# A batched matrix logarithm: two intermediate matrices handed over in halves, and one of the iterates made symmetric half as often

## The chip, the cores and the metric

The kernel runs on one core of a Trainium2 chip. The metric is the time of one execution on the device in microseconds (us). The core has five engines with their own instruction streams, which are ordered among each other only by semaphores: TensorE (PE, with its weight loads as PEld), VectorE (DVE), ScalarE (ACT), GpSimd (POOL) and SyncE (SP, which issues the DMAs here).

## The reference

The input x has 512 images of 16 channels, each a 64x64 matrix. Four layers follow each other, every one of the form x + layer(groupnorm(x)). The first is the one that the change touches:

```python
w_sm = sparsemax(weights)
logs = _sym_matfunc(x, lambda w: jnp.log(jnp.maximum(w, EPS)))   # eigh, log of eigenvalues, back
mixed = jnp.einsum('ic,bcmn->bimn', w_sm, logs)
return _sym_matfunc(mixed, jnp.exp)
```

The other three (a mix of channels in a ring with a leaky threshold and a min-max scaling, and two 3x3 circular convolutions) come after it and are left alone by the change.

## The kernel before, in words

The stages run one behind the other: the group statistics, the matrix logarithm (`spectral_log`), the mix of channels, the matrix exponential (`spectral_exp`) and the three other layers (`conv_layers`).

`spectral_log` finds no eigenvalues. It brings each matrix to a symmetric X and applies 16 polynomial steps to it (a Newton-like iteration for the sign, in which S gathers the logarithm). One step computes, with constants h, d, weight and c of that step:

- Y = X X on PE, into the PSUM tile ps; then G = h I + Y on DVE (L543)
- GG = G G on PE, into pg; then V = d I + GG on DVE (L547)
- XV = X V on PE, into ps; then the next X = c XV on ACT (L515)
- S gathers weight times GG on DVE (L553) and plus or minus G on POOL (L392), in two tiles that change places from step to step.

In every fourth step (`SYM = 4`), X is made symmetric: ACT holds XV times 0.5 c in a tile of its own (L513), PE computes VX = V X into pg as well, and DVE adds 0.5 c VX to the held half and so makes the next X (L560).

A lot is 2 images of 16 channels, 32 matrices, laid out as 128 partitions by 1024 columns: two matrices are stacked on the partitions, and the columns are 2 images by 8 pairs by 64. In PSUM a lot's product fills two banks of 512 columns. Two lots (l = 0 and 1) run in turns: on each engine lot 0's instruction comes first and lot 1's behind it. A group is these two lots, and there are 128 groups. A product is 64 matmuls of 64x64 (`crossed_product`), 8 column blocks j by 2 images by 2 halves of the partitions; before its first matmul stands an empty instruction that takes the wait. Its last matmul adds one to the lot's `product_ready`.

The order of the work is written out by hand. On PE a step is Y0 Y1, GG0 GG1, XV0 XV1, and then the loop's branch; on DVE it is G0 G1, V0 V1, S0 S1, and in a symmetrising step X0 X1 behind them. The semaphores g_ready, v_ready and x_ready (one per lot) say that G, V and X are written; each counts up by one per step, and PE's waits name the count as an expression in the loops' variables. At the end of a group come the sign's last product and the load of the next group's matrices, which ACT has brought to scale during the steps (L504, two instructions a step).

`spectral_exp` has the same kinds of instruction in a smaller size: its products consist of 32 matmuls, and its DVE instructions (L901 to L913) take 128x512 from PSUM, as two pieces of 256 columns in two banks.

Of the kernel before, what the change touches and what calls it, by code (L numbers as in the profile page):

```python
# [7 lines left out]
ALU = mybir.AluOpType  # L8
# [7 lines left out]
CG = C // 2  # L16
LOT = 2
W = LOT * CG * N
LOTS = 2
BANK = 512  # L20
# [48 lines left out]
def build(nc, x, w_mix, w_ring, bias_ring, w_conv2, w_conv3, out):  # L69
    B = x.shape[0]  # L70
    stats = nc.dram_tensor("stats", (B, 2 * CG), F32).ap()
    logs = nc.dram_tensor("logs", (B, C, N, N), F32).ap()
    mixed = nc.dram_tensor("mixed", (B, C, N, N), F32).ap()
    x1 = nc.dram_tensor("x1", (B, P, BLOCKS * N), F32).ap()
    group_statistics(nc, x, stats)
# [8 lines left out]
    return t.rearrange("b (g c) h w -> b (c h) g w", c=2)  # L84


def lot_product(pe, psum, lhsT, rhs):

    pe.nop(nofuse=True)
    for window in range(LOT):
        for j in range(CG):
            for half in range(2):
                b = (window + half) % LOT
                rows = slice(half * HALF, half * HALF + HALF)
                cols = slice(b * BANK + j * N, b * BANK + j * N + N)
                last = pe.matmul(psum[rows, cols], lhsT[rows, cols], rhs[rows, cols], start=True, stop=True)
    return last


def crossed_product(pe, psum, lhsT, rhs):

    pe.nop(nofuse=True)
    for j in range(CG):
        for b in range(LOT):
            for half in range(2):  # L110
                rows = slice(half * HALF, half * HALF + HALF)
                to = half ^ b
                there = slice(to * HALF, to * HALF + HALF)
                cols = slice(b * BANK + j * N, b * BANK + j * N + N)
                last = pe.matmul(psum[there, cols], lhsT[rows, cols], rhs[rows, cols], start=True, stop=True)  # L115
    return last
# [176 lines left out]
def spectral_log(nc, x, stats, logs):  # L293

    B = x.shape[0]
    GROUPS = B // (LOT * LOTS)
    STEPS = len(Plan.LOG_STEPS)  # L300
    LOG_EPS = math.log(LOG_FLOOR)
    SYM = 4
    rows, _, constant = square_plan()
    x_v, logs_v = lot_view(x), lot_view(logs)

    with ExitStack() as ctx:
# [9 lines left out]
        ident = sb("log_ident", [P, W])  # L316
# [5 lines left out]
        X = sb("log_X", [P, LOTS, W])  # L322
        G = sb("log_G", [P, LOTS, W])
        V = sb("log_V", [P, LOTS, W])
# [5 lines left out]
        ps = [ctx.enter_context(nc.psum_tensor(f"log_ps{i}", [P, W], F32)) for i in range(LOTS)]  # L330
        pg = [ctx.enter_context(nc.psum_tensor(f"log_pg{i}", [P, W], F32)) for i in range(LOTS)]
# [6 lines left out]
        product_ready = sems("log_product")  # L338
        g_ready = sems("log_g_ready")
        v_ready = sems("log_v_ready")  # L340
# [9 lines left out]
        block = ctx.enter_context(nc.Block())  # L350

        CONSTS = 2
        XS = STEPS + 1


# [20 lines left out]
        @block.gpsimd  # L376
        def _(pool):
            build_identity(pool, ident, const_step, ident_ready)
            pool.wait_ge(ident_ready, 1)
            pool.tensor_scalar(half_constant[:, :], ident[:, :], 0.5 * constant, None, ALU.mult).then_inc(consts, 1)  # L380
            pool.tensor_scalar(floor[:, :], ident[:, :], LOG_EPS, None, ALU.mult).then_inc(consts, 1)  # L381
            for l in range(LOTS):
                pool.memset(credit[:, l:l + 1], 0.0).then_inc(stored[l], 1)
            pool.wait_ge(consts, CONSTS)

            def step(g, k):
                to = S[(k + 1) % 2]
                for l in range(LOTS):
                    pool.wait_ge(g_ready[l], g * STEPS + k + 1)
                    if k > 0:  # L390
                        pool.wait_ge(v_summed[l], g * STEPS + k)
                    pool.tensor_tensor(to[:, l, :], half_constant[:, :] if k == 0 else to[:, l, :], G[:, l, :],  # L392
                                       ALU.add if rows[k][3] else ALU.subtract).then_inc(g_summed[l], 1)

            def end(g):
                for l in range(LOTS):
                    pool.wait_ge(l_ready[l], g + 1)
                    pool.tensor_tensor(S[0][:, l, :], V[:, l, :], floor[:, :], ALU.add).then_inc(lf_ready[l], 1)

            with pool.Fori(0, GROUPS) as g:  # L400
                for k in range(STEPS):
                    step(g, k)
                end(g)
# [49 lines left out]
        @block.tensor  # L453
        def _(pe):
            pe.wait_ge(ident_ready, 1)

            def transpose(g, l):
                pe.wait_ge(xs_ready[l], g + 1)
                lot_product(pe, ps[l], xs[:, l], ident).then_inc(product_ready[l], 1)

            def steps(g):
                with pe.Fori(0, STEPS // SYM) as q:
                    with pe.Fori(0, SYM) as j:
                        for l in range(LOTS):
                            pe.wait_ge(x_ready[l], g * XS + q * SYM + j + 1)
                            crossed_product(pe, ps[l], X[:, l], X[:, l]).then_inc(product_ready[l], 1)
                        for l in range(LOTS):
                            pe.wait_ge(g_ready[l], g * STEPS + q * SYM + j + 1)
                            crossed_product(pe, pg[l], G[:, l], G[:, l]).then_inc(product_ready[l], 1)
                        for l in range(LOTS):  # L470
                            pe.wait_ge(v_ready[l], g * STEPS + q * SYM + j + 1)
                            crossed_product(pe, ps[l], X[:, l], V[:, l]).then_inc(product_ready[l], 1)
                    for l in range(LOTS):
                        pe.wait_ge(v_summed[l], g * STEPS + q * SYM + SYM)
                        crossed_product(pe, pg[l], V[:, l], X[:, l]).then_inc(product_ready[l], 1)

            def end(g, more):
                if more:
                    for l in range(LOTS):
                        pe.wait_ge(x_ready[l], g * XS + XS)  # L480
                        transpose(g + 1, l)
                for l in range(LOTS):
                    pe.wait_ge(x_ready[l], g * XS + XS)
                    pe.wait_ge(l_ready[l], g + 1)
                    lot_product(pe, pg[l], X[:, l], V[:, l]).then_inc(product_ready[l], 1)

            for l in range(LOTS):
                transpose(0, l)
            with pe.Fori(0, GROUPS - 1) as g:
                steps(g)  # L490
                end(g, True)
            steps(GROUPS - 1)
            end(GROUPS - 1, False)

# [34 lines left out]
        def _(dve):  # L529
# [7 lines left out]
            def step(g, k):  # L537
                h, d, _, _, weight = rows[k]
                for l in range(LOTS):
                    dve.wait_ge(product_ready[l], count_y(g, k))  # L540
                    if k > 0:
                        dve.wait_ge(g_summed[l], g * STEPS + k)
                    nc.vector.scalar_tensor_tensor(G[:, l, :], ident[:, :], h, ps[l][:, :],  # L543
                                                   ALU.mult, ALU.add).then_inc(g_ready[l], 1)
                for l in range(LOTS):
                    dve.wait_ge(product_ready[l], count_gg(g, k))
                    nc.vector.scalar_tensor_tensor(V[:, l, :], ident[:, :], d, pg[l][:, :],  # L547
                                                   ALU.mult, ALU.add).then_inc(v_ready[l], 1)
                to = S[k % 2]
                for l in range(LOTS):  # L550
                    if k > 0:
                        dve.wait_ge(g_summed[l], g * STEPS + k)
                    nc.vector.scalar_tensor_tensor(to[:, l, :], pg[l][:, :], weight,  # L553
                                                   half_constant[:, :] if k == 0 else to[:, l, :],
                                                   ALU.mult, ALU.add).then_inc(v_summed[l], 1)
                if k % SYM == SYM - 1:
                    for l in range(LOTS):
                        dve.wait_ge(product_ready[l], count_vx(g, k))
                        dve.wait_ge(xv_held[l], g * (STEPS // SYM) + k // SYM + 1)
                        nc.vector.scalar_tensor_tensor(X[:, l, :], pg[l][:, :], 0.5 * rows[k][2], XV[:, l, :],  # L560
                                                       ALU.mult, ALU.add).then_inc(x_ready[l], 1)
# [963 lines left out]
```

## Time and profile before

| | |
|---|---|
| median of 3 runs | 27,791.17 us (27,782.34 to 27,796.05) |
| profiled execution | 27,786.92 us, its span 27,785.0 us |
| mean granted TensorE clock | 0.981 |
| DMA, over the span | 48 GB/s |

The profile is one execution, recorded instruction by instruction. Busy time is the sum of an engine's instructions; the idle time before an instruction is put down to what released it. In a timeline, neighbouring instructions of one kind are drawn together, with their count and the time from the first's start to the last's end. DVE starts an instruction shortly before the one in front of it has ended, so two of them last less than twice as long as one.

### The profile page before, as it was taken

The numbers are of one execution on the slowest core, as the hardware profiler recorded it, in microseconds if no ns is written. First come the engines' busy times: TensorE is split into PE (matmuls) and PEld (weight loads), VectorE is DVE, ScalarE is ACT, GpSimd is POOL, SyncE is SP. The second block draws the span as 40 slices with busy tenths as digits, with TensorE's granted clock in tenths as the row PEclk, the third lists the DMA queues.
The fourth block names the chain that finished last, engine by engine and source line by source line (L and its number), as shares of the span: only waits on it lengthen the run. The fifth ranks groups of instructions, "written<-read, shape, count | busy, mean of one in ns | idle before, by whom it ended". The sixth has DMA issues, their size and how long they took to land. (4 is left out here: it accounts for less than half of the span.)

```text
span 27785.0 us, 2162331 instructions
## 1 busy us (share of the span) xinstructions
PE 23793.0 (86%) x1020938; PEld 19134.4 (69%) x1020938; DVE 21803.4 (78%) x24054; ACT 8297.3 (30%) x12290; POOL 12096.8 (44%) x7491
## 2 busy tenths in 40 slices
PE   4888888888888888888888888887799989999998
PEld 3888888888888888888888888884588833333333
DVE  8888888888888888888888888884466655555555
ACT  1222223222222223222222223221233333333333
POOL 2555555555555555555555555551255510000000
PEclk9999999999999999999999999998999999999999
DMA  5000000000000000000000000005888722211221
GB/s 204 18 17 19 19 19 15 19 19 19 18 17 19 19 19 15 19 19 19 17 17 19 19 19 15 19 19 231 246 163 163 163 52 50 48 48 48 49 50 46
DMA packets 3411801, 1414.71 MB, mean 51 GB/s; under 512 B 3288544, under 2 KB 3288864, under 8 KB 3387168
## 3 DMA queue, kind: packets, MB, share of 16 engines
q1 hardware_dynamic: 3411744, 1413.99, 20.2%
q8 instruction: 32, 0.52, 0.0%
q14 instruction: 25, 0.20, 0.0%
HBM read 809.67 MB, written 536.90 MB: 48 GB/s over the span
## 5 line engine op out<-in xcount | busy, mean ns | idle before, releaser
L392 POOL TENSOR_TENSOR log_S<-log_S,log_G 128x1024 f32<-128x1024 f32 x3840 | 9039.8, 2376 | 6985.8 <-DVE log_G L543 6985.8
L515 ACT ACTIVATE log_X<-log_ps 128x1024 f32<-128x1024 f32 x3072 | 3147.8, 1025 | 10472.2 <-PE log_ps L115 10314.8
L115 PE MATMUL log_pg<-log_G 64*64 64x64 f32 x262144 | 4766.8, 223 | 1252.6 <-DVE log_G L543 1251.8
L543 DVE SCALAR_TENSOR_TENSOR log_G<-log_ident,log_ps 128x1024 f32<-128x1024 f32 x4096 | 4817.0, 1217 | 1046.7 <-PE log_ps L115 1046.7
L115 PEld LDWEIGHTS log_pg<-log_G 64*64 64x64 f32 x262144 | 4385.3, 137 | 1630.2 <-issue 1474.0
L547 DVE SCALAR_TENSOR_TENSOR log_V<-log_ident,log_pg 128x1024 f32<-128x1024 f32 x4096 | 4827.5, 1219 | 543.4 <-PE log_pg L115 543.4
L115 PE MATMUL log_ps<-log_V,log_X 64*64 64x64 f32 x262144 | 4736.8, 222 | 589.3 <-DVE log_V L547 586.7
L115 PEld LDWEIGHTS log_ps<-log_V,log_X 64*64 64x64 f32 x262144 | 4359.3, 136 | 960.4 <-issue 805.9
L115 PE MATMUL log_ps<-log_X 64*64 64x64 f32 x262144 | 4463.4, 221 | 612.9 <-ACT log_X L515 370.4
L115 PEld LDWEIGHTS log_ps<-log_X 64*64 64x64 f32 x262144 | 4199.1, 134 | 877.2 <-issue 831.6
L553 DVE SCALAR_TENSOR_TENSOR log_S<-log_pg,log_S 128x1024 f32<-128x1024 f32 x3840 | 4510.0, 1216 | 0.0
L1194 PE MATMUL net_ps<-net_PAD,net_main 128*128 128x512 f32 x6144 | 3016.5, 634 | 292.1 <-POOL net_PAD L1097 292.1
L1194 PEld LDWEIGHTS net_ps<-net_PAD,net_main 128*128 128x128 f32 x6144 | 1137.5, 196 | 1912.4 <-issue 1566.0
L1091 POOL COPY net_PAD<-net_PAD 128x16 f32<-128x16 f32 x512 | 109.8, 215 | 4903.7 <-ACT net_PAD L1240 4903.6
L513 ACT ACTIVATE log_XV<-log_ps 128x1024 f32<-128x1024 f32 x1024 | 1049.2, 1025 | 2611.4 <-PE log_ps L115 2557.0
L504 ACT ACTIVATE log_xs<-log_xin,log_stat 128x64 f32<-128x64 f32 x4096 | 1553.8, 429 | 13.4 <-POOL log_floor L381 13.4
L1202 PE MATMUL net_ps<-net_PAD,net_circ 32*32 32x512 f32 x12288 | 1454.0, 602 | 0.0
L560 DVE SCALAR_TENSOR_TENSOR log_X<-log_pg,log_XV 128x1024 f32<-128x1024 f32 x1024 | 1206.3, 1220 | 221.9 <-PE log_pg L115 221.9
L892 ACT ACTIVATE exp_E<-exp_ps 128x512 f32<-128x512 f32 x1536 | 834.2, 601 | 1651.3 <-PE exp_ps L151 1651.0
L1366 DVE TENSOR_TENSOR net_X<-net_ps,net_X 128x1024 f32<-128x1024 f32 x256 | 313.6, 1225 | 1232.6 <-PE net_ps L1194 1232.6
L151 PE MATMUL exp_ps<-exp_E 64*64 64x64 f32 x65536 | 1161.2, 221 | 68.4 <-issue 54.1
L151 PEld LDWEIGHTS exp_ps<-exp_E 64*64 64x64 f32 x65536 | 1101.5, 134 | 115.7 <-issue 110.0
(158 smaller groups left out, 20168.2 us busy)
## 6 DMA issues: line engine op xcount, KB each, us to landing
stat_X<-in_x SPq DMA_DIRECT2D x64, 2048.0 KB, 10.7
log_xin<-in_x SPq DMA_DIRECT2D x512, 256.0 KB, 3.2
logs<-log_F SPq DMA_DIRECT2D x512, 256.0 KB, 3.4
mix_src<-logs SPq DMA_DIRECT2D x64, 2048.0 KB, 12.9
mixed<-mix_dst SPq DMA_DIRECT2D x64, 2048.0 KB, 7.3
exp_M<-mixed SPq DMA_DIRECT2D x512, 256.0 KB, 4.5
exp_XR<-in_x SPq DMA_DIRECT2D x512, 256.0 KB, 4.1
x<-exp_OUT SPq DMA_DIRECT2D x512, 256.0 KB, 4.1
```

What stands on the lines that cost most here:

```text
L115: last = pe.matmul(psum[there, cols], lhsT[rows, cols], rhs[rows, cols], start=True, stop=True)
L151: last = pe.matmul(psum[there, out], lhsT[rows, cols], rhs[rows, cols], start=True, stop=True)
L392: pool.tensor_tensor(to[:, l, :], half_constant[:, :] if k == 0 else to[:, l, :], G[:, l, :], ALU.add if rows[k][3] else ALU.subtract).the ...
L504: ins = nc.scalar.activation(xs[:, l, cols], xin[:, l, cols], ACT.Identity, bias=stat[:, l, b, CG + j:CG + j + 1], scale=stat[:, l, b, j:j ...
L513: nc.scalar.mul(XV[:, l, :], ps[l][:, :], 0.5 * rows[k][2]).then_inc(xv_held[l], 1)
L515: nc.scalar.mul(X[:, l, :], ps[l][:, :], rows[k][2]).then_inc(x_ready[l], 1)
L543: nc.vector.scalar_tensor_tensor(G[:, l, :], ident[:, :], h, ps[l][:, :], ALU.mult, ALU.add).then_inc(g_ready[l], 1)
L547: nc.vector.scalar_tensor_tensor(V[:, l, :], ident[:, :], d, pg[l][:, :], ALU.mult, ALU.add).then_inc(v_ready[l], 1)
L553: nc.vector.scalar_tensor_tensor(to[:, l, :], pg[l][:, :], weight, half_constant[:, :] if k == 0 else to[:, l, :], ALU.mult, ALU.add).then ...
L560: nc.vector.scalar_tensor_tensor(X[:, l, :], pg[l][:, :], 0.5 * rows[k][2], XV[:, l, :], ALU.mult, ALU.add).then_inc(x_ready[l], 1)
L1194: last = pe.matmul(outs[r], main[r][:, j - 1, dx, :], pads[r][:, 1:1 + BLOCKS, dx:dx + N], start=(dx == 0), stop=(dx == TAPS - 1))
L1202: pe.matmul(outs[r][there], circ[rows, j - 1, dx, there], pads[r][rows, first:first + BLOCKS, dx:dx + N], start=False, stop=False)
```

## The change

It has two parts, both in `spectral_log`.

G and V are written by DVE in two instructions each: the first takes the first 256 columns of both images, the second the other 256. Each adds one to g_ready or v_ready. PE's products GG and XV are issued in two parts (column blocks 0 to 3 and 4 to 7), and each part has a wait of its own; Y and VX are issued in two parts too, without a second wait. POOL waits for both halves of G. The products still add to `product_ready` once, with their last matmul.

`SYM` is 8 in place of 4, so that X is made symmetric in 2 of the 16 steps and not in 4.

```diff
+def halves_of(t, part):
+    return t.rearrange("p (b n) -> p b n", b=LOT)[:, :, part * BANK // 2:(part + 1) * BANK // 2]

-def crossed_product(pe, psum, lhsT, rhs):
+def crossed_product(pe, psum, lhsT, rhs, part):
     pe.nop(nofuse=True)
-    for j in range(CG):
+    for j in range(part * CG // 2, (part + 1) * CG // 2):
...
-    SYM = 4
+    SYM = 8
...
+        PARTS = 2
...
-                    pool.wait_ge(g_ready[l], g * STEPS + k + 1)
+                    pool.wait_ge(g_ready[l], PARTS * (g * STEPS + k + 1))
...
-                            crossed_product(pe, ps[l], X[:, l], X[:, l]).then_inc(product_ready[l], 1)
+                            crossed_product(pe, ps[l], X[:, l], X[:, l], 0)
+                            crossed_product(pe, ps[l], X[:, l], X[:, l], 1).then_inc(product_ready[l], 1)
                         for l in range(LOTS):
-                            pe.wait_ge(g_ready[l], g * STEPS + q * SYM + j + 1)
-                            crossed_product(pe, pg[l], G[:, l], G[:, l]).then_inc(product_ready[l], 1)
+                            pe.wait_ge(g_ready[l], PARTS * (g * STEPS + q * SYM + j) + 1)
+                            crossed_product(pe, pg[l], G[:, l], G[:, l], 0)
+                            pe.wait_ge(g_ready[l], PARTS * (g * STEPS + q * SYM + j) + 2)
+                            crossed_product(pe, pg[l], G[:, l], G[:, l], 1).then_inc(product_ready[l], 1)
... (X V in the same way, with v_ready; V X as X X)
-                    nc.vector.scalar_tensor_tensor(G[:, l, :], ident[:, :], h, ps[l][:, :],
-                                                   ALU.mult, ALU.add).then_inc(g_ready[l], 1)
+                    for part in range(PARTS):
+                        nc.vector.scalar_tensor_tensor(halves_of(G[:, l, :], part), halves_of(ident[:, :], part), h,
+                                                       halves_of(ps[l][:, :], part),
+                                                       ALU.mult, ALU.add).then_inc(g_ready[l], 1)
... (V in the same way, from pg)
```

## Rows read from the trace of the kernel before

**Rows 1.** The page: busy time, share of the span and instructions of each engine

```profile
PE 23793.0 (86%) x1020938; PEld 19134.4 (69%) x1020938; DVE 21803.4 (78%) x24054; ACT 8297.3 (30%) x12290; POOL 12096.8 (44%) x7491
```

**Rows 2.** The page's costliest groups: count | busy us, mean ns | idle before, releaser

```profile
L515 ACT ACTIVATE log_X<-log_ps 128x1024 f32<-128x1024 f32 x3072 | 3147.8, 1025 | 10472.2 <-PE log_ps L115 10314.8
...
L543 DVE SCALAR_TENSOR_TENSOR log_G<-log_ident,log_ps 128x1024 f32<-128x1024 f32 x4096 | 4817.0, 1217 | 1046.7 <-PE log_ps L115 1046.7
...
L547 DVE SCALAR_TENSOR_TENSOR log_V<-log_ident,log_pg 128x1024 f32<-128x1024 f32 x4096 | 4827.5, 1219 | 543.4 <-PE log_pg L115 543.4
...
L553 DVE SCALAR_TENSOR_TENSOR log_S<-log_pg,log_S 128x1024 f32<-128x1024 f32 x3840 | 4510.0, 1216 | 0.0
...
L560 DVE SCALAR_TENSOR_TENSOR log_X<-log_pg,log_XV 128x1024 f32<-128x1024 f32 x1024 | 1206.3, 1220 | 221.9 <-PE log_pg L115 221.9
```

**Rows 3.** Timeline, DVE: start us, us, instruction, count [idle before, releaser]

```profile
12006.72 2.34 DVE L543 SCALAR_TENSOR_TENSOR log_G<-log_ident,log_ps 128x1024 f32<-128x1024 f32 x2
...
12015.38 2.35 DVE L543 SCALAR_TENSOR_TENSOR log_G<-log_ident,log_ps 128x1024 f32<-128x1024 f32 x2 [0.60 <-PE log_ps L115]
12017.97 2.35 DVE L547 SCALAR_TENSOR_TENSOR log_V<-log_ident,log_pg 128x1024 f32<-128x1024 f32 x2 [0.24 <-PE log_pg L115]
...
12023.18 2.35 DVE L543 SCALAR_TENSOR_TENSOR log_G<-log_ident,log_ps 128x1024 f32<-128x1024 f32 x2 [0.59 <-PE log_ps L115]
...
12152.55 2.34 DVE L543 SCALAR_TENSOR_TENSOR log_G<-log_ident,log_ps 128x1024 f32<-128x1024 f32 x2
```

**Rows 4.** Timeline, PE, the same stretch

```profile
12008.08 3.16 PE L115 MATMUL log_pg<-log_G 64*64 64x64 f32 x128 [2.23 <-DVE log_G L543]
...
12016.75 2.29 PE L115 MATMUL log_pg<-log_G 64*64 64x64 f32 x128 [0.54 <-DVE log_G L543]
12019.33 2.29 PE L115 MATMUL log_ps<-log_V,log_X 64*64 64x64 f32 x128 [0.30 <-DVE log_V L547]
12021.87 2.14 PE L115 MATMUL log_ps<-log_X 64*64 64x64 f32 x128 [0.25 <-ACT log_X L515]
```

**Rows 5.** Timeline, PE, cut so that lot 0's product stands alone

```profile
12021.87 1.16 PE L115 MATMUL log_ps<-log_X 64*64 64x64 f32 x64 [0.25 <-ACT log_X L515]
```

**Rows 6.** Timeline, ACT and POOL, the same step

```profile
12020.55 2.15 ACT L515 ACTIVATE log_X<-log_ps 128x1024 f32<-128x1024 f32 x2 [5.00 <-PE log_ps L115]
...
12016.68 4.72 POOL L392 TENSOR_TENSOR log_S<-log_S,log_G 128x1024 f32<-128x1024 f32 x2 [3.97 <-DVE log_G L543]
```

**Rows 7.** Timeline, DVE, a symmetrising step and the start of the next

```profile
12031.02 2.35 DVE L543 SCALAR_TENSOR_TENSOR log_G<-log_ident,log_ps 128x1024 f32<-128x1024 f32 x2 [0.64 <-PE log_ps L115]
...
12035.88 2.35 DVE L553 SCALAR_TENSOR_TENSOR log_S<-log_pg,log_S 128x1024 f32<-128x1024 f32 x2
12038.66 2.36 DVE L560 SCALAR_TENSOR_TENSOR log_X<-log_pg,log_XV 128x1024 f32<-128x1024 f32 x2 [0.43 <-PE log_pg L115]
12041.33 2.35 DVE L543 SCALAR_TENSOR_TENSOR log_G<-log_ident,log_ps 128x1024 f32<-128x1024 f32 x2 [0.32 <-PE log_ps L115]
```

**Rows 8.** Timeline, DVE, the exponential's instructions of 128x512

```profile
20597.45 0.68 DVE L904 SCALAR_TENSOR_TENSOR exp_R<-exp_ps,exp_R 128x512 f32<-128x512 f32 x1
20598.04 0.68 DVE L901 SCALAR_TENSOR_TENSOR exp_H<-exp_ps,exp_b 128x512 f32<-128x512 f32 x1
...
20600.44 2.47 DVE L908 SCALAR_TENSOR_TENSOR exp_C<-exp_ps,exp_c 128x512 f32<-128x512 f32 x4
```

**Rows 9.** Timeline, PE, the exponential's products of 32 matmuls

```profile
20600.67 0.69 PE L151 MATMUL exp_ps<-exp_H,exp_U 64*64 64x64 f32 x32 [0.50 <-DVE exp_R L904]
...
20608.64 2.21 PE L151 MATMUL exp_ps<-exp_E 64*64 64x64 f32 x128 [0.20 <-issue]
```

**Rows 10.** Stretches: us, busy of PE, PEld, DVE, ACT, POOL, granted clock, DMA, GB/s

```profile
12008.10:12010.90 2.80, 2.80 (x125) 2.80 (x128) 2.18 (x2) 0.00 (x0) 2.80 (x2) 0.62 0.97 216
12015.40:12022.80 7.40, 6.31 (x372) 5.84 (x367) 6.95 (x6) 2.30 (x4) 4.72 (x2) 1.00 0.00 0
```

**Rows 11.** Timeline, PE's weight loads, the head of a Y pair

```profile
12021.84 2.03 PEld L115 LDWEIGHTS log_ps<-log_X 64*64 64x64 f32 x128 [0.35 <-issue]
```

More of the change, by code:

```diff
@@ L465, in steps @@
                             pe.wait_ge(x_ready[l], g * XS + q * SYM + j + 1)
-                            crossed_product(pe, ps[l], X[:, l], X[:, l]).then_inc(product_ready[l], 1)
+                            crossed_product(pe, ps[l], X[:, l], X[:, l], 0)
+                            crossed_product(pe, ps[l], X[:, l], X[:, l], 1).then_inc(product_ready[l], 1)
                         for l in range(LOTS):
-                            pe.wait_ge(g_ready[l], g * STEPS + q * SYM + j + 1)
-                            crossed_product(pe, pg[l], G[:, l], G[:, l]).then_inc(product_ready[l], 1)
+                            pe.wait_ge(g_ready[l], PARTS * (g * STEPS + q * SYM + j) + 1)
+                            crossed_product(pe, pg[l], G[:, l], G[:, l], 0)
+                            pe.wait_ge(g_ready[l], PARTS * (g * STEPS + q * SYM + j) + 2)
+                            crossed_product(pe, pg[l], G[:, l], G[:, l], 1).then_inc(product_ready[l], 1)
                         for l in range(LOTS):
-                            pe.wait_ge(v_ready[l], g * STEPS + q * SYM + j + 1)
-                            crossed_product(pe, ps[l], X[:, l], V[:, l]).then_inc(product_ready[l], 1)
+                            pe.wait_ge(v_ready[l], PARTS * (g * STEPS + q * SYM + j) + 1)
+                            crossed_product(pe, ps[l], X[:, l], V[:, l], 0)
+                            pe.wait_ge(v_ready[l], PARTS * (g * STEPS + q * SYM + j) + 2)
+                            crossed_product(pe, ps[l], X[:, l], V[:, l], 1).then_inc(product_ready[l], 1)
                     for l in range(LOTS):
                         pe.wait_ge(v_summed[l], g * STEPS + q * SYM + SYM)
-                        crossed_product(pe, pg[l], V[:, l], X[:, l]).then_inc(product_ready[l], 1)
+                        crossed_product(pe, pg[l], V[:, l], X[:, l], 0)
+                        crossed_product(pe, pg[l], V[:, l], X[:, l], 1).then_inc(product_ready[l], 1)
             def end(g, more):
@@ L542, in step @@
                         dve.wait_ge(g_summed[l], g * STEPS + k)
-                    nc.vector.scalar_tensor_tensor(G[:, l, :], ident[:, :], h, ps[l][:, :],
-                                                   ALU.mult, ALU.add).then_inc(g_ready[l], 1)
+                    for part in range(PARTS):
+                        nc.vector.scalar_tensor_tensor(halves_of(G[:, l, :], part), halves_of(ident[:, :], part), h,
+                                                       halves_of(ps[l][:, :], part),
+                                                       ALU.mult, ALU.add).then_inc(g_ready[l], 1)
                 for l in range(LOTS):
                     dve.wait_ge(product_ready[l], count_gg(g, k))
-                    nc.vector.scalar_tensor_tensor(V[:, l, :], ident[:, :], d, pg[l][:, :],
-                                                   ALU.mult, ALU.add).then_inc(v_ready[l], 1)
+                    for part in range(PARTS):
+                        nc.vector.scalar_tensor_tensor(halves_of(V[:, l, :], part), halves_of(ident[:, :], part), d,
+                                                       halves_of(pg[l][:, :], part),
+                                                       ALU.mult, ALU.add).then_inc(v_ready[l], 1)
                 to = S[k % 2]
```

## The prediction

> **What bounds the kernel now.** The page's busy line comes first: PE is busy for 86% of the span, DVE for 78%, POOL for 44% and ACT for 30% [rows 1]. No engine is full, so the limit has to be found in the stage that the change touches. The costliest lines say which stage it is: log_G, log_V and log_S together hold over 14 ms of DVE, and DVE's idle time before log_G (1046.7 us), log_V (543.4 us) and log_X (221.9 us) is nearly always ended by PE [rows 2]. The timeline of one step then shows a loop. DVE's log_G rows begin at 12015.38 and 12023.18, so an ordinary step lasts 7.80 us; in it DVE stands idle only before G (0.59) and V (0.24) [rows 3]; S follows V without a gap [rows 7]. PE runs three pairs of products, with a gap before each pair [rows 4].
>
> I follow one turn of the loop, with rows 3 and 4. G starts at 15.38, and V starts at 17.97 (2.59 later), when lot 0's GG product, which had to wait for the whole of G0, is through. The second V ends at 17.97 + 2.35 = 20.32. PE's last XV product ends at 19.33 + 2.29 = 21.62, so it takes 0.14 to hand over and 1.16 to run; 1.16 is one product of 64 matmuls [rows 5]. PE then stands for 0.25 around its loop's end, and Y0 runs from 21.87 to 23.03; G starts 0.15 later. Together 2.59 + 2.35 + 0.14 + 1.16 + 0.25 + 1.16 + 0.15 = 7.80. ACT's copy of X (it starts at 20.55 [rows 6], and the first of the two, 1.02 long [rows 2], ends at 21.57) is inside the loop, but PE's last XV product and its loop's end come later than it.
>
> A symmetrising step is longer: G at 12031.02, next G at 12041.33, 10.31 us [rows 7]. It adds the VX pair on PE, two more DVE operations (2.36) and their waits.
>
> **Part one: halves.** Four DVE instructions of 128x1024 per step become eight of 128x512. The trace of before has no such log_G, but it has 128x512 instructions with the same operands (PSUM and a constant in, SBUF out, two pieces of 256 in different banks): exp_H and exp_R start 0.59 apart, four of exp_C take 2.47, and one lasts 0.68, so the starts lie (2.47 - 0.68) / 3 = 0.597 apart [rows 8]. The large ones start 1.13 apart (2.35 for two, less 1.22). Two halves therefore hold DVE for 1.19 in place of 1.13, and four pairs add about 0.25 to a step. Bounds for the start distance of a half: 0.57 (half of 1.13) if there were no fixed part, 0.68 if the halves did not overlap at all. I take 0.597, the nearest row.
>
> PE now has two waits in each GG and XV product, and an extra empty instruction in the middle of each Y product. The exponential has products of 32 matmuls one behind the other: 128 matmuls in four products take 2.21, and the Y pair with two products takes 2.14, so two more boundaries cost 0.07, 0.035 each [rows 4, 9]. I take 0.04 for a boundary whose data is there, and the 0.14 of the hand-over where PE really waits. Bounds: 0, and 0.25, the gap at PE's loop end [rows 4], if the register arithmetic of the new waits is not hidden. In the code the four waits for g and v in a step ask for one value now and for two values after, and no gap but those at the heads of the pairs is seen in the rows; so I leave the arithmetic at nothing.
>
> Queued behind a second-half wait on PE stand that half's 32 matmuls and then the other lot's product, and behind XV1's the next step's Y pair; DVE waits for the first and ACT and DVE for the others, so a late second half delays all of them by as much.
>
> The new turn of the loop, in the same terms:
> - G start to V start. G0's first half is ready after 0.68, its second after 0.597 + 0.68 = 1.28; with 0.14 and a half product of 0.69 (32 matmuls [rows 9]) GG0 ends at 2.11, 0.4 sooner than now. But DVE is then still busy with G1: it is free after 4 x 0.597 = 2.39. DVE itself sets V's start: 2.39 for 2.59.
> - V start to the end of V1's second half: 3 x 0.597 + 0.68 = 2.47 (now 2.35).
> - Hand-over 0.14, then only half a product is left: 0.69 for 1.16.
> - PE's loop end 0.25, Y0 with its middle boundary 1.16 + 0.04, hand-over to DVE 0.15.
>
> The sum is 2.39 + 2.47 + 0.14 + 0.69 + 0.25 + 1.20 + 0.15 = 7.29; I use 7.30, which is 0.50 less than now. Next behind the loop is DVE: 8 x 0.597 + 2 x 1.13 = 7.04 of 7.30, so only 0.26 is left to gain there. What hides the rest: GG's second halves lie behind DVE's work on G1 with 0.2 to spare; the X copy on ACT ends at 2.39 + 2.11 + 0.06 + 1.02 = 5.58 (0.06 is its start behind XV0), and Y starts at 5.94, so 0.2 is to spare after a hand-over; if that cover were gone, ACT would set the loop and each 0.1 would cost 180 us. POOL now waits for the second half, 0.06 later than for the whole; its two sums take 4.72 of the step [rows 6] and nothing waits for them before the next one. Semaphore traffic on SP's and ACT's side is unchanged.
>
> **Part two: symmetric in every eighth step.** Of 16 steps in a group, the fourth and the twelfth become ordinary: 10.31 becomes 7.30, 3.01 each. It takes away 512 VX products, 512 log_X instructions on DVE and turns 512 XV copies into X copies. The two symmetrising steps that stay (the eighth and the sixteenth) gain nothing: their second S starts at 8 x 0.597 + 1.13 = 5.91 after G instead of 12035.88 + 1.13 - 12031.02 = 5.99 [rows 7], and two more boundaries on PE (VX, Y0) take 0.08 back. The end of a group is untouched.
>
> **The sum.** A group lasts from 12006.72 to 12152.55, 145.83 [rows 3], and there are 128 of them. Twelve ordinary steps save 0.50 each (6.0), two symmetrising steps 3.01 each (6.02): 12.02 per group, 1,539 us in all. The profiled execution took 27,786.92 (span 27,785.0 and 1.9 around it); less 1,539 that is 26,248. The median of the runs is 4 us above the profiled time: 26,252, which I round to 26,250.
>
> A check from the other side: all DVE idle before G and V is 1,590 us [rows 2], and two steps' excess of 2.51 x 256 = 643 goes with the symmetrising. Even with PE free, the halves could give at most 1,590 - 2,048 x 0.25 = about 1,080, so the whole could give about 1,720: 26,065 is the floor while a half takes 0.597. With 0.57 the floor falls by 8 x 0.03 x 1,800 = 430.
>
> One more unknown is the clock. At the first step of this group the granted clock is 0.62 on average over 2.8 us, while in the step behind it is 1.00 [rows 10]; these are stretches at the lower of the two levels (1.2 GHz and 2.4 GHz). They follow PE's gaps at the end of a group. The GG pair then takes 3.16 instead of 2.29 [rows 4], and the step 15.38 - 6.72 = 8.66 [rows 3]. I leave this first step's 0.86 as it is; without the lower clock in any group, or with it twice as long, the result moves by about 110 us either way.
>
> **Rivals.**
> 1. Only the symmetrising counts. Something that the loop above doesn't show holds the step at 7.80, and the halves give nothing: 27,787 - 256 x 2.51 = 27,144. For it: three engines work in turns, and a fourth wait may be late. Against it: the terms of the loop add up to 7.80 without a remainder.
> 2. The halves do not overlap on DVE: start distance 0.68. The step is then 7.30 + 8 x 0.08 = 7.94, the symmetrising one 10.31 + 0.6 + 0.1 = 11.0; per group 12 x 0.14 - 2 x 2.37 + 2 x 0.7 = -1.7, 27,570. Against it: rows 8, where eight such instructions run 0.60 apart. The Trainium skill (VectorE: DVE Perf Modes, "The DRAIN you can't avoid") says that the next operation does not start until the pipe is empty, which would be this rival, and adds that an operation which is not held starts earlier. The rows here show starts 0.09 before the end of the one in front, as in the second case.
> 3. Slower: PE becomes the bound by its waits. If each of the eight half waits per step opened a gap of 0.35, as the loads have at the head of a Y pair [rows 11], PE would need 6 x 0.94 (a product less its last matmul's 0.22) + 8 x 0.35 + 0.47 (loop end and tail) = 8.9 per step, and 1.1 more in a symmetrising one; per group 12 x 1.1 - 2 x 1.4 + 2 x 1.1 = 12.6, 29,400. It decides from a gap of about 0.25, where PE's step is 8.1 and the whole comes out level with before. Against it: the waits inside a pair show far smaller gaps, and the four-product rows of the exponential (0.04).
> 4. The change doesn't do what it says: PE's first half products do not begin until the second halves are written. Then 0.06 and 0.13 come on top of G and V and 0.12 on PE, the step is 8.1, and with two symmetrising steps less the time is 27,790, no change. Against it: each half adds to the semaphore, and the first wait asks for one less.
>
> The Trainium skill (VectorE: DVE Perf Modes, errata section) also says that many small tiles pay a fixed latency each, and gives 120 + N cycles at 0.96 GHz for PSUM to SBUF. By it a half would be an estimated 0.66 and a whole 1.19, so a pair of halves 0.13 dearer instead of 0.07; the trace has the whole at 1.22 and the distance at 1.13, so I go by the rows.
>
> **How the numbers follow.** Forecast 0.86, within it a spread of 0.15 on the step (some 290 us) and the clock; rival 1: 0.05; rival 2: 0.03; rival 3: 0.04; rival 4: 0.02. The range, 26,000 to 26,850, reaches from just under the floor to a step of 7.6 (0.3 x 1,792 = 540 us) with some clock on top, and leaves out the rivals; it should hold 8 in 10. Below 0.2% (56 us) a change can't be told from none; faster takes the forecast and rivals 1 and 2 (0.94), same is rival 4 (0.02), slower rival 3 (0.04).
>
> **What would show it.** Right: log_G and log_V as 128x512, 8192 of each, of 0.68; V starting 2.39 after G with no idle before it; log_G's first halves 7.30 apart; DVE idle before G about 0.25; 512 log_X instructions on L560's successor; S at 128x1024 unchanged. Halves 0.68 apart mean rival 2; a PE gap over 0.2 before the second half products, though their data is there, means rival 3. A step under 7.1 would mean that I have DVE too dear.

## The result, and the profile after

The changed kernel takes 25,924.24 us (median, 25,915.72 to 25,931.56) against 27,791.68 before: a ratio of 0.9328, 95% interval 0.9312 to 0.9345. It is faster by 1,867 us. The forecast was 26,250 with a range down to 26,000, so the direction and the loop of the prediction hold and the size does not: the time lies 76 us below the range and 326 us below the forecast.

The page of the profile after: busy time, then the costliest groups that answer to [rows 2], then the instruction queue.

```profile
PE 23737.2 (92%) x988170; PEld 19612.6 (76%) x988170; DVE 21526.5 (83%) x31734; ACT 8298.3 (32%) x12290; POOL 12095.7 (47%) x7491
...
L529 ACT ACTIVATE log_X<-log_ps 128x1024 f32<-128x1024 f32 x3584 | 3674.4, 1025 | 10058.1 <-PE log_ps L121 10058.1
...
L558 DVE SCALAR_TENSOR_TENSOR log_G<-log_ident,log_ps 128x512 f32<-128x512 f32 x8192 | 5077.1, 681 | 100.6 <-PE log_ps L121 46.5
...
L564 DVE SCALAR_TENSOR_TENSOR log_V<-log_ident,log_pg 128x512 f32<-128x512 f32 x8192 | 5061.1, 678 | 5.4 <-PE log_pg L121 4.4
...
L571 DVE SCALAR_TENSOR_TENSOR log_S<-log_pg,log_S 128x1024 f32<-128x1024 f32 x3840 | 4501.4, 1212 | 0.0
...
q8 instruction: 32, 0.52, 0.0%
```

DVE's idle time before G and V has nearly gone from this list: 106 us, where [rows 2] had 1,590. Not all of it is gone: two DVE instructions in a row overlap by some 0.08, so a wait of about that length leaves no idle time that could be listed. The halves are 0.68 long, as the exponential's were [rows 8].

The timeline of two steps and of a group's start, on DVE; it answers to [rows 3].

```profile
12007.35 2.47 DVE L558 SCALAR_TENSOR_TENSOR log_G<-log_ident,log_ps 128x512 f32<-128x512 f32 x4
...
12021.71 2.48 DVE L558 SCALAR_TENSOR_TENSOR log_G<-log_ident,log_ps 128x512 f32<-128x512 f32 x4
12024.11 2.47 DVE L564 SCALAR_TENSOR_TENSOR log_V<-log_ident,log_pg 128x512 f32<-128x512 f32 x4
12026.50 2.34 DVE L571 SCALAR_TENSOR_TENSOR log_S<-log_pg,log_S 128x1024 f32<-128x1024 f32 x2
12028.87 1.28 DVE L558 SCALAR_TENSOR_TENSOR log_G<-log_ident,log_ps 128x512 f32<-128x512 f32 x2
...
12138.04 2.47 DVE L558 SCALAR_TENSOR_TENSOR log_G<-log_ident,log_ps 128x512 f32<-128x512 f32 x4
```

An ordinary step lasts 28.87 - 21.71 = 7.16 (the median over all groups is 7.16 as well), and a group 12138.04 - 12007.35 = 130.69, where [rows 3] had 145.83. V starts 2.40 after G, as forecast.

The same stretch on PE, with the first products of the group; it answers to [rows 4].

```profile
12008.17 2.48 PE L121 MATMUL log_pg<-log_G 64*64 64x64 f32 x128 [1.70 <-DVE log_G L558]
...
12024.94 2.48 PE L121 MATMUL log_ps<-log_V,log_X 64*64 64x64 f32 x128
12027.56 2.25 PE L121 MATMUL log_ps<-log_X 64*64 64x64 f32 x128
```

XV ends at 24.94 + 2.48 = 27.42 and Y starts at 27.56: PE's loop end stands for 0.14, where [rows 4] had 0.25. The first GG pair of the group takes 2.48, no longer than any other, where [rows 4] had 3.16 at the lower clock. Over the 2.8 us behind its start the granted clock is 1.00, where [rows 10] had 0.62:

```profile
12008.40:12011.20 2.80, 2.80 (x164) 2.75 (x156) 2.80 (x6) 0.00 (x0) 2.50 (x2) 1.00 0.97 215
```

And the symmetrising step on DVE, to [rows 7]:

```profile
12062.33 2.34 DVE L571 SCALAR_TENSOR_TENSOR log_S<-log_pg,log_S 128x1024 f32<-128x1024 f32 x2
12065.13 2.35 DVE L578 SCALAR_TENSOR_TENSOR log_X<-log_pg,log_XV 128x1024 f32<-128x1024 f32 x2 [0.46 <-PE log_pg L121]
12067.81 2.48 DVE L558 SCALAR_TENSOR_TENSOR log_G<-log_ident,log_ps 128x512 f32<-128x512 f32 x4 [0.32 <-PE log_ps L121]
```

From the first S to the next G it takes 5.48, in [rows 7] 5.45; a whole one takes 10.28 in the median, and gained next to nothing, as forecast.

### The profile page after: what moved, and what is told of

Read it like the earlier page. It is cut to its first block and busy times, and to the rows that moved or that the text cites. A ratio compares the mean times of both kernels' runs of the same rounds, so it can differ in the third digit from the quotient of the medians.

```text
span 25914.0 us, 2112157 instructions
## 1 busy us (share of the span) xinstructions
PE 23737.2 (92%) x988170; PEld 19612.6 (76%) x988170; DVE 21526.5 (83%) x31734; ACT 8298.3 (32%) x12290; POOL 12095.7 (47%) x7491
## 5 line engine op out<-in xcount | busy, mean ns | idle before, releaser
L529 ACT ACTIVATE log_X<-log_ps 128x1024 f32<-128x1024 f32 x3584 | 3674.4, 1025 | 10058.1 <-PE log_ps L121 10058.1
L121 PE MATMUL log_pg<-log_G 64*64 64x64 f32 x262144 | 5096.7, 223 | 216.7 <-DVE log_G L558 215.1
L558 DVE SCALAR_TENSOR_TENSOR log_G<-log_ident,log_ps 128x512 f32<-128x512 f32 x8192 | 5077.1, 681 | 100.6 <-PE log_ps L121 46.5
L121 PE MATMUL log_ps<-log_V,log_X 64*64 64x64 f32 x262144 | 5094.0, 223 | 3.6 <-issue 3.6
L564 DVE SCALAR_TENSOR_TENSOR log_V<-log_ident,log_pg 128x512 f32<-128x512 f32 x8192 | 5061.1, 678 | 5.4 <-PE log_pg L121 4.4
L121 PEld LDWEIGHTS log_pg<-log_G 64*64 64x64 f32 x262144 | 4811.1, 134 | 311.5 <-issue 230.5
L121 PE MATMUL log_ps<-log_X 64*64 64x64 f32 x262144 | 4607.8, 221 | 370.2 <-issue 87.3
L121 PEld LDWEIGHTS log_ps<-log_V,log_X 64*64 64x64 f32 x262144 | 4806.8, 134 | 91.8 <-issue 3.8
L854 POOL TENSOR_TENSOR exp_U<-exp_M,exp_shift 128x512 f32<-128x512 f32 x512 | 652.4, 1274 | 1196.4 <-DMA exp_M<-mixed 1191.1
L1220 PEld LDWEIGHTS net_ps<-net_PAD,net_circ 32*32 32x32 f32 x12288 | 337.1, 106 | 1107.7 <-issue 1107.7
```

The costliest lines, as they stand in the source:

```text
L529: nc.scalar.mul(X[:, l, :], ps[l][:, :], rows[k][2]).then_inc(x_ready[l], 1)
L558: nc.vector.scalar_tensor_tensor(halves_of(G[:, l, :], part), halves_of(ident[:, :], part), h, halves_of(ps[l][:, :], part), ALU.mult, ALU ...
L564: nc.vector.scalar_tensor_tensor(halves_of(V[:, l, :], part), halves_of(ident[:, :], part), d, halves_of(pg[l][:, :], part), ALU.mult, ALU ...
L854: pool.tensor_tensor(U[:, l, :], M[:, l, :], shift_tile[:, :], ALU.add).then_inc(m_taken[l], 1)
L1220: pe.matmul(outs[r][there], circ[rows, j - 1, dx, there], pads[r][rows, first:first + BLOCKS, dx:dx + N], start=False, stop=False)
```

## The experiments

The question was where the 326 us beyond the forecast came from: from the halves, from the rarer symmetrising, or from something beside them. Theory A was formed from the trace after: the loop of the prediction is right, but two of its terms were too large (PE's loop end 0.14 and not 0.25, the boundary inside Y nothing and not 0.04). A step is counted from the start of one G to the start of the next, over all groups of the trace. Where no interval stands beside a time, it is that of a single execution.

**Each part alone.** First the halves with X symmetric in every fourth step as before:

```diff
-    SYM = 8
+    SYM = 4
```

> G and V in halves, X symmetric in every fourth step as before. Theory A (the loop of the prediction, but with PE's loop end at 0.14 in place of 0.25 and the boundary inside Y at nothing): ordinary step 7.16, symmetrising step 10.28, so 25,924 + 256 x 3.12 = 26,720 us, and few stretches at the lower clock. Rival B (the loop's terms on record were right, 0.50 per step, and the rest of the gain came with the rarer symmetrising): step 7.30, about 27,020 us, lower clock once in most groups.

It took 26,679 us: step 7.16 in the median, symmetrising step 10.18. This part's unforecast gain is in the step, as theory A has it; rival B falls. The symmetrising step is 0.10 shorter than theory A has it, which makes 3 x 128 x 0.10 = 38 of the 41 us by which the run lies under 26,720; why it is shorter here than in the changed kernel is not known. Then the kernel before with `SYM = 8` and nothing else:

> The kernel before with X symmetric in every eighth step, G and V whole. Theory A: ordinary step 7.80, two symmetrising steps of 10.31 less per group: 27,791 - 256 x 2.52 = 27,145 us, up to 87 us less if the stretches at the lower clock go. Rival B: the unforecast gain (some 330 us) is this part's: about 26,820 us.

It took 27,122 us, with steps of 7.80 and 10.31. The two parts are worth 1,115 and 673 us alone (27,795 beside them) and 1,867 together: an ordinary step that takes a symmetrising one's place is shorter in the changed kernel. That alone would make 256 x 0.64 = 164 us where 79 are seen. Part of what stands against it is the first step of a group, whose gain either part brings by itself: 8.42 in the mean before, 7.24 with the halves alone, 7.97 with the rarer symmetrising alone and 7.25 with both.

**One matrix whole.** In the first of two kernels V is one DVE instruction again, and XV has one wait; in the second it is G and GG.

```diff
-                    for part in range(PARTS):
-                        nc.vector.scalar_tensor_tensor(halves_of(V[:, l, :], part), ...
+                    nc.vector.scalar_tensor_tensor(V[:, l, :], ident[:, :], d, pg[l][:, :],
+                                                   ALU.mult, ALU.add).then_inc(v_ready[l], 1)
```

> The changed kernel with V whole (one DVE instruction, one wait per XV product), G still in halves. Theory A: G to V 2.40, V1 ends 2.35 later, hand-over 0.14, whole product 1.16, PE's loop end back at 0.25 because 64 matmuls follow its last wait, Y0 1.16, hand-over 0.15: step 7.61, and the symmetrising ones 0.1 shorter; 25,924 + 128 x (14 x 0.45 - 0.25) = 26,700 us. Rival C (each half matrix is worth the same 0.32 of the 0.64): step 7.48, about 26,500 us.

> The changed kernel with G whole, V still in halves. Theory A: G to V 2.59, V1 ends 2.47 later, hand-over and half a product 0.83, loop end 0.14, Y0 1.16, hand-over 0.15: step 7.34; 25,924 + 128 x (14 x 0.185 + 0.25) = 26,290 us. Rival C (each is worth the same): step 7.48, about 26,500 us.

They took 26,691 and 26,374 us, with median steps of 7.60 and 7.36; theory A had 7.61 and 7.34, the equal split 7.48 for both. V in halves is worth 0.44 of a step and G in halves 0.20. The second time lies 84 us above theory A's 26,290; the first step of its groups takes 7.84 in the mean and not 7.25, at the lower clock more often (see "The clock" below), which is the larger part of it. The timelines of PE show the loop end's gap with V whole (first fence) and with G whole (second):

```profile
12016.53 2.29 PE L121 MATMUL log_ps<-log_V,log_X 64*64 64x64 f32 x128 [0.43 <-DVE log_V L562]
12019.06 2.15 PE L121 MATMUL log_ps<-log_X 64*64 64x64 f32 x128 [0.24 <-ACT log_X L528]
```

```profile
12013.46 2.46 PE L121 MATMUL log_ps<-log_V,log_X 64*64 64x64 f32 x128
12016.06 2.24 PE L121 MATMUL log_ps<-log_X 64*64 64x64 f32 x128
```

16.53 + 2.29 = 18.82 to 19.06 is 0.24; 13.46 + 2.46 = 15.92 to 16.06 is 0.14. The short gap goes with V's halves, not with G's.

**What makes the gap short.** Only lot 1's wait for V moves to the head of its product, for both halves at once; the product is still issued in two parts.

```diff
-                            pe.wait_ge(v_ready[l], PARTS * (g * STEPS + q * SYM + j) + 1)
+                            pe.wait_ge(v_ready[l], PARTS * (g * STEPS + q * SYM + j) + 1 + l)
```

> The changed kernel, but PE's XV product of lot 1 waits for both halves of V1 at its head; it is still issued in two parts. Theory A (PE's loop end stands for 0.25 when a whole product of 64 matmuls follows its last long wait, and for 0.14 when 32 follow): step 2.40 + 2.47 + 0.14 + 1.16 + 0.25 + 1.16 + 0.15 = 7.73, 25,924 + 128 x 14 x 0.574 = 26,950 us, and the gap between XV and Y is 0.25. Rival D (the gap is short because the products are issued in parts): gap 0.14, step 7.62, about 26,755 us.

It took 26,962 us, step 7.73, and the gap is back at 0.24 (18.66 + 1.16 = 19.82 to 20.06):

```profile
12018.21 1.02 ACT L529 ACTIVATE log_X<-log_ps 128x1024 f32<-128x1024 f32 x1 [4.43 <-PE log_ps L121]
12018.66 1.16 PE L121 MATMUL log_ps<-log_V,log_X 64*64 64x64 f32 x64 [0.50 <-DVE log_V L564]
12020.06 2.15 PE L121 MATMUL log_ps<-log_X 64*64 64x64 f32 x128 [0.24 <-issue]
```

So it is the 64 matmuls behind the wait that last holds PE that make it 0.25, not the way they are issued. Nor is it ACT's copy of X, for which Y waits too: here the copy for lot 0 ends at 18.21 + 1.02 = 19.23, 0.83 before Y starts.

**The boundary without a wait.** Y in eight parts, each with the empty instruction in front:

```diff
-                            crossed_product(pe, ps[l], X[:, l], X[:, l], 0)
-                            crossed_product(pe, ps[l], X[:, l], X[:, l], 1).then_inc(product_ready[l], 1)
+                            for j8 in range(CG - 1):
+                                eighth_product(pe, ps[l], X[:, l], X[:, l], j8)
+                            eighth_product(pe, ps[l], X[:, l], X[:, l], CG - 1).then_inc(product_ready[l], 1)
```

> The changed kernel with Y in eight parts instead of two: six more empty instructions in each Y product, none of them with a wait. Theory A (such a boundary costs nothing): step 7.16, 25,925 us. The price of the prediction, 0.04 each: Y0 is 0.24 longer and lies in the loop, step 7.40, 26,350 us.

It took 25,939 us. The Y pair is as long as with two parts, 2.25, and Y0, the product that lies in the loop, takes 1.16 as it did whole [rows 5]:

```profile
12021.38 2.25 PE L133 MATMUL log_ps<-log_X 64*64 64x64 f32 x128
```

Before, the pair took 2.14 [rows 4]. The 0.11 between is not the boundary's: in the changed kernel and in this one Y1 starts 0.14 behind the end of ACT's copy of X for lot 1 (medians), so it waits for that copy. G1 comes later still, 0.26 behind Y1's end, when DVE is through with G0.

**Fewer loop ends.** PE's inner loop gets two steps per turn:

```diff
-                    with pe.Fori(0, SYM) as j:
+                    with pe.Fori(0, SYM // 2) as jj:
+                        for odd in range(2):
...
-                            pe.wait_ge(x_ready[l], g * XS + q * SYM + j + 1)
+                                pe.wait_ge(x_ready[l], g * XS + q * SYM + 2 * jj + odd + 1)
```

> The changed kernel with two steps in each turn of PE's inner loop, so that the loop's end comes behind every second step only. Theory A (the loop's end still holds Y0 back by 0.10; without it ACT's copy of X or DVE, which needs 7.04 a step, sets the step): 7.05 and 7.16 in turns, mean 7.10, 25,924 - 14 x 128 x 0.05 = 25,830 us. Rival E (DVE alone is already the bound, and its own waits make the 7.16): no change, 25,920 us.

It took 28,959 us (ratio to before 1.0416, interval 1.0398 to 1.0433): slower than before, which neither theory had. In its later steps the loop does what theory A says. From G to G it is 7.05 without a loop end between, 7.23 with one, and 7.05 again:

```profile
12046.31 2.48 DVE L559 SCALAR_TENSOR_TENSOR log_G<-log_ident,log_ps 128x512 f32<-128x512 f32 x4 [2.06 <-PE log_ps L121]
...
12050.89 1.02 ACT L530 ACTIVATE log_X<-log_ps 128x1024 f32<-128x1024 f32 x1 [4.37 <-PE log_ps L121]
...
12052.05 2.36 PE L121 MATMUL log_ps<-log_X 64*64 64x64 f32 x128
...
12053.36 2.48 DVE L559 SCALAR_TENSOR_TENSOR log_G<-log_ident,log_ps 128x512 f32<-128x512 f32 x4
...
12060.59 2.48 DVE L559 SCALAR_TENSOR_TENSOR log_G<-log_ident,log_ps 128x512 f32<-128x512 f32 x4
...
12067.64 2.48 DVE L559 SCALAR_TENSOR_TENSOR log_G<-log_ident,log_ps 128x512 f32<-128x512 f32 x4
```

So rival E falls: DVE was not the bound at 7.16. Without the loop end Y starts 0.14 behind ACT's copy of X (50.89 + 1.02 = 51.91 to 52.05), which is the next thing that it waits for.

But the first two steps behind each entry into the loop take 9.9 to 11.5 in the median, and the symmetrising step in front of the second entry 15.1, and PE's pauses there are mostly put down to issue. The page's instruction queue, and PE behind a symmetrising step:

```profile
q8 instruction: 2576, 42.21, 0.6%
```

```profile
12015.66 2.29 PE L121 MATMUL log_pg<-log_X,log_V 64*64 64x64 f32 x128 [0.44 <-DVE log_S L572]
12022.60 4.03 PE L121 MATMUL log_ps<-log_X 64*64 64x64 f32 x125 [4.64 <-issue]
```

The queue moves 42 MB where the changed kernel moves 0.52: PE's instructions are loaded anew. The 2,544 additional packets are 20 per group, of 16 KB each. The turn of a group now has 18 products of 128 PE instructions, 2,304, where it had 12, 1,536. The Trainium skill (Runtime: NRT & Kernel Launch, "Instruction fetch mechanics") gives PE's instruction memory as 2,048 instructions, refilled in blocks of 16 KiB; the two kernels lie on the two sides of that figure, and the size of the packets agrees. No kernel here lies close to it, so the figure itself is not tested. Part of the loss is the clock: it is at its lower level (1.2 GHz) in 291 stretches of the stage, where the changed kernel has 8. Over the Y pair in the fence above the granted clock is 0.50, and the pair takes 4.03.

The same kernel with X symmetric in the sixteenth step only; it changes how the iterate is kept, so only its time is read here:

> The kernel above (two steps per turn of PE's loop) with X symmetric in the sixteenth step only. Theory A: one symmetrising step of 10.28 per group becomes an ordinary one of 7.1 or 7.16: 128 x 3.15 = 400 us less than the kernel above, about 25,430 us. Rival F (a rarer symmetrising step gives less because the lower clock comes back): less than 300 us.

It took 26,957 us (ratio to before 0.9693, interval 0.9676 to 0.9709), 2,002 less than the kernel above, five times what theory A has for the symmetrising step. PE's inner loop is then entered once per group and not twice, and the instruction queue moves 1,424 packets and not 2,576. Around the second entry the kernel above had intervals of 15.1, 9.9 and 11.5 in place of 10.3 and two of 7.1: 12 us per group, some 1,540 us. The 460 that are left are near theory A's 400, but as a difference of two kernels that both load instructions anew they don't settle rival F.

**A shorter rest behind the last wait.** Lot 1's V in three parts, so that 16 matmuls follow the last wait:

```diff
+V_PARTS = (((0, 4), (4, 8)), ((0, 4), (4, 6), (6, 8)))
...
+                            for i, (lo, hi) in enumerate(V_PARTS[l]):
+                                pe.wait_ge(v_ready[l], len(V_PARTS[l]) * (g * STEPS + q * SYM + j) + i + 1)
+                                last = blocks_product(pe, ps[l], X[:, l], V[:, l], lo, hi)
```

> The changed kernel with lot 1's V handed over in three parts (blocks 0 to 3, 4 and 5, 6 and 7). Theory A (what sets a step is the way from V1's end over PE's rest of XV1, the loop's end and Y0): 16 matmuls are left behind the last wait in place of 32, about 0.1 less, but DVE then needs 0.06 more, 7.10 a step, and becomes the bound: step 7.11, 25,924 - 1,792 x 0.045 = 25,845 us. Rival E (DVE is already the bound in the changed kernel, the 0.11 idle per step being its own): 0.06 more per step, 7.22, about 26,030 us.

It took 26,013 us (ratio 0.9359, interval 0.9346 to 0.9372), slower than with two parts, and its step is 7.20 to 7.22. The time is rival E's, but not for rival E's reason: G still waits for PE's Y0 here, and the steps of 7.05 above show that DVE was not the bound. The gap in front of Y has grown to 0.28 (22.45 + 2.40 = 24.85 to 25.13):

```profile
12021.62 2.54 DVE L584 SCALAR_TENSOR_TENSOR log_V<-log_ident,log_pg 128x512 f32<-128x512 f32 x5
...
12022.45 2.40 PE L109 MATMUL log_ps<-log_V,log_X 64*64 64x64 f32 x128
12025.13 2.10 PE L141 MATMUL log_ps<-log_X 64*64 64x64 f32 x128 [0.29 <-ACT log_X L549]
```

Three gaps, 0.25, 0.14 and 0.28 with 64, 32 and 16 matmuls behind the last wait, look as if the rule "fewer matmuls, shorter gap" were wrong. But this kernel does not test 16. By the records of single matmuls, PE begins the last 16 of XV1 0.21 behind the end of V's last instruction (24.16 in the fence), and the 16 before them 0.30 behind the end of their part of V; where PE really waits for V it begins after 0.15. So both parts are ready before PE gets to them, and it runs on without a pause. The last wait that holds PE here is the one at the head of XV1, with all 64 matmuls behind it. Sorted by that wait the gaps agree: 0.24 to 0.29 in the five kernels with 64 (before; X symmetric in every eighth step alone; V whole; the late wait; this one), and 0.14 in the five with 32 (changed; halves alone; G whole; Y in eight parts; the longer gap below). A second reading fits the last two kernels as well: counted from the end of V1's last instruction, Y starts 0.98 later with two parts and 0.97 here (medians), as if PE needed a time of its own for the loop's end behind the last wait, whatever it runs meanwhile. By that, 64 matmuls would leave no longer a gap than 32, and they leave 0.24. So what makes the gap isn't shown. Nor is it shown whether the 0.04 by which this kernel's gap is the longest comes from its waits, whose values are products with 3.

**The clock.** In the trace's record of the granted clock the logarithm's stage has 79 stretches at the lower level (1.2 GHz) before, and 8 after. The kernels with G whole had 19 and 44 (X symmetric in every eighth step alone; G whole), those with G in halves at most 13, the two that load instructions anew aside. PE's gap in front of a group's first GG is 2.2 us with G whole [rows 4] and 1.7 with halves. The experiment makes that gap longer in the changed kernel and leaves the steps alone:

```diff
-                    nc.vector.tensor_tensor(F[:, l, :], pg[l][:, :], S[0][:, l, :], ALU.add).then_inc(f_ready[l], 1)
+                    for c in range(0, W, P):
+                        last = nc.vector.tensor_tensor(F[:, l, c:c + P], pg[l][:, c:c + P], S[0][:, l, c:c + P], ALU.add)
+                    last.then_inc(f_ready[l], 1)
```

> The changed kernel with each of the two last additions of a group (log_F) in eight pieces: DVE takes some 0.87 longer before the next group's first G, and PE's gap there grows from 1.70 to about 2.6 us. Theory G (the stretches at the lower clock come with the length of that gap; the kernels with G whole had 2.2 and 19 to 79 such stretches, those with G in halves 1.7 and at most 13): more than 40 stretches, 25,924 + 111 + about 60 = 26,095 us. Rival H (they don't depend on it): about as few as in the changed kernel, 26,035 us.

It took 26,122 us, with 99 such stretches. The timeline of PE and the stretch behind the group's start:

```profile
12018.62 3.18 PE L121 MATMUL log_pg<-log_G 64*64 64x64 f32 x128 [2.59 <-DVE log_G L558]
```

```profile
12018.65:12021.45 2.80, 2.80 (x125) 2.78 (x128) 2.80 (x5) 0.00 (x0) 2.29 (x1) 0.69 0.97 215
```

The GG pair is back at 3.2 us, and the first step of a group takes 7.90 in the mean, where the changed kernel has 7.25. Theory G holds in this: with the longer gap the lower clock is back, and with it 0.65 per group, 83 us. (The other 116 of the 198 us are the longer end of a group itself, 0.91 each.) But the length of the gap does not decide alone. In the three kernels with G whole it is 2.23 us in front of every group, and yet the stretches number 79, 44 and 19; what decides there isn't known. What one of them costs can be read off the kernel before, at the same gap: the first step of a group takes 8.75 in the mean where one falls into it, and 7.82 where none does.

## Why the prediction was wrong in size

The loop was right, and so was what it turns into: V's start set by DVE's four halves of 0.597 (2.40 measured, 2.39 forecast), V1's end, the half product, the hand-overs. No rival came to pass. DVE's halves overlap as the exponential's did, and the hand-over to a second half takes 0.15, no more than one to a whole product took.

The step that failed is the line of the new loop that reads "PE's loop end 0.25, Y0 with its middle boundary 1.16 + 0.04". Measured, it is 0.14 and 1.16. I took the 0.25 over from the loop before although the part of the product in front of it was halved, and the gap depends on how many matmuls PE runs behind the last wait that holds it (64 with the late wait for V1: 0.24; 32 with two waits: 0.14). That much the runs show; the reason stays open. I took the 0.04 from products of the exponential, whose boundaries do carry waits; a boundary without one costs nothing (Y in eight parts). With the measured terms the sum is 2.40 + 2.47 + 0.14 + 0.69 + 0.14 + 1.16 + 0.15 = 7.15, where 7.16 was measured. Together the two terms are 0.14 or 0.15 per step, over the 14 ordinary steps of 128 groups some 255 us of the 326.

The rest is what I left as it was. The first step of a group lost its stretches at the lower clock: its mean fell from 8.42 to 7.25, which is 0.5 more than an ordinary step's gain, some 66 us. The prediction named this unknown and its size, 110 us, but gave the side no direction; that G's first half shortens the very gap in front of those stretches could have been read from it. The rarer symmetrising alone also took most of these stretches away (79 to 19), with the gap as it was, and for that the runs give no reason. The last step and the end of a group are 0.18 shorter (20.30 to 20.12 in the mean), another 23 us. Of the kernels above, those with G in halves have it (20.09 to 20.12 with the same end of a group, 20.19 and 20.22 with V1 in three parts or late), those with G whole don't (20.28 to 20.32); I have not taken it further apart. The three make 344 us. Ten go back outside the groups (9,184 us ahead of the first G and behind the last before, 9,194 after), and the profiled execution lies 9 us under the median.

The symmetrising part came as forecast: 673 us alone, 2.52 x 256 = 645 by the rows. Of the two symmetrising steps that stayed, the eighth gained 0.04 (10.32 to 10.28); the sixteenth lies in the end of the group.

A second step failed, and the lower end of the range stood on it: the floor of 26,065, which DVE's idle time gave. It charges every step with the 0.25 by which halves lengthen DVE's work back to back. Measured, the part of an ordinary step that isn't listed as idle on DVE went from 6.97 to 7.13, 0.16 more, because a pause that goes away gives back the 0.08 by which two instructions overlap. The 0.09 between are some 180 us over 2,048 steps. The prediction's own sum for DVE alone, 7.04 a step, contradicts the floor: it leaves 0.26 x 1,792 = 466 us below the forecast, some 25,780.

## What to carry to other kernels

Where two engines hand matrices to each other in a ring, split the one whose consumer is last in the turn: here V's halves were worth more than twice G's, in part because they also shortened the gap at the loop's end. When a piece in front of a loop's end or of a wait is made shorter, the fixed time behind it doesn't stay what it was; price it from rows with the new length, or bound it from both sides. Before unrolling a loop on PE, count its instructions: six more products in a group's turn, 768 instructions, cost 3,035 us here, the lower clock behind the pauses included.

## What the runs showed of the hardware that I had not expected

- PE's gap around a loop's end was 0.24 to 0.29 us in the five kernels in which it ran 64 matmuls without a pause in front of it, and 0.14 in the five in which it ran 32.
- An empty PE instruction without a wait between matmuls had no price: 25,939 against 25,924 us with six more of them in every Y product.
- A PE loop of 2,304 instructions per turn of the outer loop loaded them again (42.21 MB against 0.52 MB), with pauses of up to 5.4 us in which the profile shows nothing but issue.
- A gap of PE of 2.6 us in place of 1.7, once per group, brought 99 stretches at 1.2 GHz in place of 8. One of 2.23 brought 79, 44 and 19 in three kernels.
